# A head with its weights rounded in eight parts and its gates made in two halves, and VectorE's turn at the shared bank moved within its slot

### What does this kernel compute?

```python
xn = _layernorm(x, axis=-1)
s = _L0_attn_ref(xn, ...)                       # 16 heads, full softmax
# _L0_ffn_ref: shared expert + 15 routed experts, the best 3 of each token
weights = softmax(xn @ gW + gb)
topv, topi = top_k(weights, 3)
gated = (one_hot(topi, 15) * topv[..., None]).sum(axis=-2)
h = gelu(einsum('btd,edf->ebtf', xn, W1) + b1)
out = shared_expert(xn) + sum over e of gated[e] * (h[e] @ W2[e] + b2[e]) + xn
x = x + s * silu(out)
# _L1_attn_ref: causal, the 32 largest scores of each row, softmax over them
# _L1_ffn_ref: 8 experts, the best 2 of each token, tokens gathered by expert
```

### What does the change do?

The head rounds W1 in eight parts, two after each of the last four copies of turned tokens, and GpSimd takes each part's rest as it comes. The router's scores go to two banks, one for each half of the tokens; VectorE makes the gates half by half, and TensorE turns each half when it is ready. In the main block, VectorE does six and not five pieces of the search ahead of the first row maxima of a chunk. It serves the shared bank at the end of the slot in which TensorE fills it, and no longer after the next slot's row maxima, nor, where the last F frame of a chunk fills it in its last slot, after the pieces that open the X frames; in F and G frames the order of VectorE's work stays as it was.

```diff
-PIECES_X = 5
+PIECES_X = 6
...
+        W1_PARTS = 8
+        GATE_BANK = [0, 1, 3, 4, 5, 6, 7, 2]
+        def w1_part(n):
+            return slice(n * TILES0 * P // W1_PARTS, (n + 1) * TILES0 * P // W1_PARTS)
...
 (ScalarE, head: after each copy of a chunk of turned tokens)
-                act.wait_ge(stage_in[0], 16)
-                nc.scalar.activation(w1hi[:, :], raw[:, :], ACT.Copy).then_inc(split, 1)
+                    if q >= NCH - W1_PARTS // 2:
+                        act.wait_ge(stage_in[0], 16)
+                        for m in range(2):
+                            w = w1_part(2 * (q - NCH + W1_PARTS // 2) + m)
+                            nc.scalar.activation(w1hi[:, w], raw[:, w], ACT.Copy).then_inc(w1_rounded, 1)
...
-                act.wait_ge(lg_dif, 1)
-                nc.scalar.activation(ex[:, :, :], dif[:, :, :], ACT.Exp).then_inc(lg_exp, 1)
-                act.wait_ge(split, 2)
+                for half in range(2):
+                    h = slice(half * NT // 2, (half + 1) * NT // 2)
+                    act.wait_ge(lg_dif, half + 1)
+                    nc.scalar.activation(ex[:, h, :], dif[:, h, :], ACT.Exp).then_inc(lg_exp, 1)
+                act.wait_ge(split, W1_PARTS)
...
 (GpSimd, head)
-                pool.wait_ge(split, 1)
-                nc.gpsimd.tensor_tensor(w1lo[:, :], raw[:, :], w1hi[:, :].bitcast(F32), ALU.subtract
-                                        ).then_inc(split, 1)
+                for n in range(W1_PARTS):
+                    pool.wait_ge(w1_rounded, n + 1)
+                    w = w1_part(n)
+                    nc.gpsimd.tensor_tensor(w1lo[:, w], raw[:, w], w1hi[:, w].bitcast(F32), ALU.subtract
+                                            ).then_inc(split, 1)
...
 (VectorE, head: the whole chain of the gates, now inside)
+                for half in range(2):
+                    n0, n1 = half * NT // 2, (half + 1) * NT // 2
+                    h = slice(n0, n1)
+                    dve.wait_ge(scored1, half + 1)
+                    nc.vector.tensor_tensor(lg[:, h, 0:NE0],
+                                            ps[:, 3 - half, 0:NT // 2 * 16].rearrange("p (t e) -> p t e", e=16)[:, :, 0:NE0],
+                                            gb0[:, :].unsqueeze(1).broadcast_to([P, NT // 2, NE0]), ALU.add
+                                            ).then_inc(lg_ready, 1)
...
 (TensorE, head)
-                last.then_inc(scored1, 1)
-                pe.wait_ge(route, 4)
+                        if q - 1 in (NCH // 2, NCH):
+                            last.then_inc(scored1, 1)
...
                 for t in range(NT):
-                    last = nc.tensor.transpose(ps[0:16, t // 4, (t % 4) * P:(t % 4 + 1) * P],
+                    if t % (NT // 2) == 0:
+                        pe.wait_ge(route, 4 * (t // (NT // 2)) + 4)
+                    last = nc.tensor.transpose(ps[0:16, GATE_BANK[t // 4], (t % 4) * P:(t % 4 + 1) * P],
                                                gates[:, t, :], ident[:, :])
...
 (VectorE, main block, each slot)
-                        for name in behind:
-                            shared(name)
-                        behind = fr.has(k)
                         if fr.n is not None:
                             upto = max(done, -(-8 * (k + 1) // n_steps))
                             for piece in range(done, upto):
                                 search(fr.n, piece)
                             done = upto
                         if fr.kind == "X" and t % 2 == 0 and t + 2 < PAIRS0:
                             take_off(c, t // 2 + 1)
+                        for name in fr.has(k):
+                            shared(name)
```

More of the change, by code:

```diff
@@ L375, in build @@
         split = sem("split")
+        w1_rounded = sem("w1_rounded")
         up_done = sem("up_done")
@@ L496, in _ @@
                     nc.scalar.activation(cols_lo[:, m, :], cols[:, m, :], ACT.Copy, scale=parts[:, m:m + 1])
-                act.wait_ge(lg_dif, 1)
-                nc.scalar.activation(ex[:, :, :], dif[:, :, :], ACT.Exp).then_inc(lg_exp, 1)
-                act.wait_ge(split, 2)
+                for half in range(2):
[3 more added lines that the diff above has]
+                act.wait_ge(split, W1_PARTS)
                 for n in range(8):
                     act.wait_ge(turned, n + 1)
-                    last = nc.scalar.activation(gT[:, n * 512:(n + 1) * 512], ps[0:16, n, :], ACT.Copy)
+                    last = nc.scalar.activation(gT[:, n * 512:(n + 1) * 512], ps[0:16, GATE_BANK[n], :], ACT.Copy)
                 last.then_inc(kept, 1)
@@ L546, in _ @@
                                             rstd[:, t:t + 1], ALU.subtract, ALU.mult).then_inc(xn_ready, 1)
-                dve.wait_ge(scored1, 1)
                 dve.wait_ge(consts, 2)
                 dve.wait_ge(first_in, 16 * len(first_weights))
[L550 to L577, removed]
+                for half in range(2):
[6 more added lines that the diff above has]
+                                            ).then_inc(lg_ready, 1)
+                    dve.wait_ge(lg_ready, 2 * half + 1)
+                    for t in range(n0, n1):
+                        nc.vector.max(l8[:, t, :], lg[:, t, :]).then_inc(lg_max, 1)
+                    dve.wait_ge(lg_max, n1)
+                    nc.vector.tensor_tensor(dif[:, h, :], lg[:, h, 0:NE0],
+                                            l8[:, h, 0:1].broadcast_to([P, NT // 2, NE0]), ALU.subtract
+                                            ).then_inc(lg_dif, 1)
+                    nc.vector.tensor_copy(rep[:, h, 0:3], l8[:, h, 0:3]).then_inc(lg_ready, 1)
+                    dve.wait_ge(lg_ready, 2 * half + 2)
+                    for t in range(n0, n1):
+                        nc.vector.match_replace(lt[:, t, :], rep[:, t, :], lg[:, t, :], TAKEN).then_inc(lg_taken, 1)
+                    dve.wait_ge(lg_exp, half + 1)
+                    nc.vector.reduce_sum(ws[:, h], ex[:, h, :], AX_X).then_inc(route, 1)
+                    dve.wait_ge(route, 4 * half + 1)
+                    nc.vector.reciprocal(rw[:, h], ws[:, h]).then_inc(route, 1)
+                    dve.wait_ge(route, 4 * half + 2)
+                    dve.wait_ge(lg_taken, n1)
+                    nc.vector.scalar_tensor_tensor(out=dif[:, h, :], in0=lt[:, h, 0:NE0], scalar=IS_TAKEN,
+                                                   in1=ex[:, h, :], op0=ALU.is_lt, op1=ALU.mult
+                                                   ).then_inc(route, 1)
+                    dve.wait_ge(route, 4 * half + 3)
+                    nc.vector.tensor_tensor(gates[:, h, 0:NE0], dif[:, h, :],
+                                            rw[:, h].unsqueeze(2).broadcast_to([P, NT // 2, NE0]), ALU.mult
+                                            ).then_inc(route, 1)
@@ L595, in _ @@
                         for t in range((q - 2) * CT, (q - 1) * CT):
-                            last = nc.tensor.matmul(ps[:, 3, t * 16:t * 16 + NE0], xT[:, t * P:(t + 1) * P],
+                            half, m = divmod(t, NT // 2)
+                            last = nc.tensor.matmul(ps[:, 3 - half, m * 16:m * 16 + NE0], xT[:, t * P:(t + 1) * P],
                                                     gw0[:, :], start=True, stop=True)
-                last.then_inc(scored1, 1)
-                pe.wait_ge(route, 4)
+                        if q - 1 in (NCH // 2, NCH):
+                            last.then_inc(scored1, 1)
                 pe.wait_ge(consts, 2)
                 for t in range(NT):
-                    last = nc.tensor.transpose(ps[0:16, t // 4, (t % 4) * P:(t % 4 + 1) * P],
+                    if t % (NT // 2) == 0:
+                        pe.wait_ge(route, 4 * (t // (NT // 2)) + 4)
+                    last = nc.tensor.transpose(ps[0:16, GATE_BANK[t // 4], (t % 4) * P:(t % 4 + 1) * P],
                                                gates[:, t, :], ident[:, :])
@@ L1596, in _ @@
                             take_off(c, t // 2 + 1)
+                        for name in fr.has(k):
+                            shared(name)
                     if fr.kind == "X" and fr.last and c + 1 < NCH:
                         split_tokens(c + 1)
-                for name in behind + uses[-4:]:
+                for name in uses[-4:]:
                     shared(name)
```

### What does the profiler show before the change?

The page is one execution under the profiler, slowest core; times in us unless marked ns, Lnnn a source line. Parts: engine busy times, 40 slices in busy tenths (PEclk is TensorE's granted clock), DMA queues, the critical chain, the costliest instruction groups (busy, mean ns, idle before and its releaser), DMA issues.

```text
span 1947.6 us, 35797 instructions
## 1 busy us (share of the span) xinstructions
PE 1598.7 (82%) x11102; PEld 1052.2 (54%) x11102; DVE 1426.6 (73%) x6603; ACT 1353.7 (70%) x2652; POOL 912.0 (47%) x851
## 2 busy tenths in 40 slices
PE   4699998988998898898899899767989888897333
PEld 4455555655655655655565555554656566665222
DVE  5214879977987888887897887887867676769464
ACT  2356877876876887886787787536887778786433
POOL 2351742652562482381372365123554555555673
PEclk9999999999999999999999899857999999997555
DMA  4231121121130130220121112001222222210111
GB/s 160 56 129 34 54 94 29 51 102 24 41 118 18 40 114 12 50 100 32 40 66 76 29 51 102 5 12 55 77 71 66 76 66 77 72 61 29 37 47 30
DMA packets 42911, 116.89 MB, mean 60 GB/s; under 512 B 7426, under 2 KB 16403, under 8 KB 41939
## 3 DMA queue, kind: packets, MB, share of 16 engines
q1 hardware_dynamic: 27312, 74.87, 11.6%
q0 software_dynamic: 12928, 38.55, 6.2%
q10 hardware_dynamic: 2482, 1.19, 0.2%
HBM read 102.00 MB, written 46.66 MB: 76 GB/s over the span
## 4 chain that ended last, share of the span: by engine, by line
PE 38%; DVE 17%; ACT 15%; issue 13%; POOL 12%; DMA 0%; ACTq 0%; DVEq 0%; POOLq 0%
PE ps L821 6%; PE ps L809 6%; DVE xr L1352 5%; DVE top L1345 4%; DVE mx L1321 4%; ACT e L1138 4%; POOL w L1704 3%; POOL hb L1617 3%; PE ps L932 3%; PE ps L894 3%; PE ps L833 2%; PE ps L883 2%; PE ps L800 2%; POOL slots_x L1692 2%; PE ps L939 2%
## 5 line engine op out<-in xcount | busy, mean ns | idle before, releaser
L1617 POOL TENSOR_TENSOR hb<-hb,gate 128x512 f32<-128x512 f32 x240 | 309.5, 1299 | 235.3 <-ACT hb L1096 234.3
L1352 DVE MATCH_REPLACE8 xr<-top,xr 128x96 f32<-128x96 f32 (+6 forms) x1344 | 402.5, 307 | 0.0
L1345 DVE MAX8 top<-xr 128x8 f32<-128x96 f32 (+6 forms) x1344 | 355.8, 311 | 8.4 <-DVE att L1395 7.4
L809 PE MATMUL ps<-hb,w 128*128 128x512 f32 x544 | 280.6, 605 | 0.0
L1321 DVE TENSOR_REDUCE mx<-ps 128x2 f32<-128x512 f32 x256 | 164.1, 687 | 151.1 <-PE ps L883 147.2
L1741 POOL TENSOR_TENSOR q<-full,high 128x256 fp32r<-128x256 f32 x64 | 47.2, 737 | 417.8 <-ACT high L1193 414.1
L1359 DVE SCALAR_TENSOR_TENSOR e<-xr,e 128x448 f32<-128x448 f32 (+1 forms) x164 | 145.5, 887 | 123.7 <-ACT e L1138 120.8
L1096 ACT ACTIVATE hb<-ps,b 128x512 f32<-128x512 f32 x272 | 182.0, 683 | 55.8 <-PE ps L802 53.9
L903 PE MATMUL ps<-ident,e 128*128 128x128 f32 x768 | 134.6, 304 | 73.0 <-ACT pts L1159 54.0
L800 PE MATMUL ps<-xhi,w1hi 128*128 128x512 f32 x272 | 176.1, 648 | 16.7 <-ACT hb L1096 9.1
L1138 ACT ACTIVATE e<-ps,nm 128x32 f32<-128x32 f32 (+7 forms) x512 | 149.9, 386 | 7.8 <-DVE xr L1352 6.3
(11 more groups left out here) (245 smaller groups left out, 3722.4 us busy)
## 6 DMA issues: line engine op xcount, KB each, us to landing
gate<-gates_t SPq DMA_DIRECT2D x120, 256.0 KB, 3.2
raw<-in_w_dram SPq DMA_DIRECT2D x1, 2176.0 KB, 14.2
w<-in_w_dram SPq DMA_DIRECT2D x1, 2176.0 KB, 17.0
xall<-in_x_dram SPq DMA_DIRECT2D x4, 512.0 KB, 6.9
out_dram<-xall SPq DMA_DIRECT2D x8, 256.0 KB, 2.3
slots_x<-g,idx POOLq DMA_INDIRECT x64, 2.6
w<-slots_y,slots POOLq DMA_INDIRECT x64
wq<-in_wq_dram ACTq DMA_DIRECT2D x2, 256.0 KB
```

The costliest lines, as they stand in the source:

```text
L809: nc.tensor.matmul(ACC, w2[:, t, :], hb[:, t % HB, :], start=(t == 0), stop=False).then_inc(down_done, 1)
L1345: nc.vector.max(top, src).then_inc(top_found, 1)
L1352: nc.vector.match_replace(rest, top, src, TAKEN).then_inc(top_taken, 1)
L1617: nc.gpsimd.tensor_tensor(h, h, gate[:, e % 4, :], ALU.mult).then_inc(gated, 1)
```

### How long did it take before?

| | before |
|---|---|
| median of the timed runs | 1944.22 us |
| profiled execution, own time | 1949.71 us |
| its span in the profile | 1947.6 us |
| PE busy | 1598.7 us (82%) |
| DVE busy | 1426.6 us (73%) |
| ACT busy | 1353.7 us (70%) |
| POOL busy | 912.0 us (47%) |
| mean granted TensorE clock | 0.904 |
| chain that ended last | PE 38%, DVE 17%, ACT 15%, issue 13%, POOL 12% |

### What happened to the run time?

The edit hardly moved the run time (-0.21%).

The changed kernel took 1940.74 us (median of 12 runs, 1935.08 to 1944.01) against 1944.12 us before (12 runs, 1939.66 to 1948.9). The ratio is 0.9979, 95% interval 0.9970 to 0.9989: faster by 0.2%, or about 4 us. The forecast was 1932.1.

The account below looks back on a forecast made before the run. The prediction took the head to hang on one chain: router scores, VectorE's gates, TensorE's turning. Taking 11.6 for the head and 0.5 for the search piece from 1944.2 gave 1932.1 us, between 1927.5 and 1937.5.

Parts of the forecast that it names:

- The head's chain is taken apart and saves 11.6: Head: gates made by halves end at 48.3 instead of 58.3 (10 us), turning saves 2.6, minus 1 for GpSimd: net 11.6.
- GpSimd's parts hold VectorE's operations, at a price of 1 us: Head: GpSimd's eight parts may hold each normalisation and first-half gate operation on VectorE for up to one part: minus 1.
- The shared bank's reordering acts in X frames alone, for few outputs: nothing: Main block: serving the shared bank in a new order touches only X frames and few outputs, so no gain or loss.
- VectorE sat idle there for 4.08 ..., so it fits: Main block, before the first row maxima: a search piece of 1.3 fits VectorE's 4.08 idle; gain 0.5 over seven chunks.
- The way to the other side: Head gains only 8, and the piece delays the maxima at six other X starts, about 10: 1946; slower given 0.02.

### Why the prediction failed in the main block and held in the head

The cause of the outcome: the change is two changes. The head's part gains 10.9 us (with it alone the kernel took 1934.3 us, ratio 0.9944), and the main block's part loses 7.2 (with it alone 1952.5 us, ratio 1.0037). Together that is 3.7 us, the 0.2% that was measured. The main block's part loses because VectorE comes late to row maxima that TensorE waits for: at the starts of chunks 3 and 6 TensorE stands still for 2.36 us each, and with the new head and the main block's part at these two starts alone the kernel took 1943.0 us (ratio 0.9982). The forecast had the first at 11.6 and the second at a gain of 0.5, so it expected 1932.1 us and the time came out at 1940.7, above its range.

**The head's chain is taken apart and saves 11.6: the mechanism held, the size within what the timed runs can tell.** The 5.93 us subtraction had been held by GpSimd's single pass, the first half's gates were made beside the remaining scores, and half of the turning was hidden. In timed runs the head's part is worth 10.9 us (interval 8.4 to 13.4). The profiled run of the changed kernel shows 13.0, with the main block's first matmul at 57.88 instead of 70.84, and that is in part luck: TensorE was at its full clock there during two early chunks of scores (0.96 us for a chunk of four tiles, 1.73 for the later ones), so that the last scores ended at 39.3. In the four other profiled runs with the whole new head and some of the main block's part it was not, the last scores ended at about 43.0, and that matmul stands at 60.05 to 61.00, 9.8 to 10.8 earlier than before the change.

**GpSimd's parts hold VectorE's operations, at a price of 1 us: right in kind, too small.** Four normalisations took 4.96 us instead of 1.11 while the parts ran, 0.96 more for each, where a part takes about 1.3, and the last transposes with all scores behind them came later by it. In the changed kernel's profile the gates were turned by 50.7 us, even ahead of the forecast (63.5 - 11.6 = 51.9), but that is the luck of the clock again. In the four profiled runs without it they were turned by 52.9 to 53.8. In the one of them with five opening pieces the last scores ended at 43.0 instead of 41.5, VectorE was free for the second half only at 43.7, where the forecast had 42, and turning that half took 3.6 where it had 2.6. So the head's forecast was too high by about 1 to 2 us in these traces. The Trainium skill, page "SBUF — State Buffer", section "Who interferes with whom", says that a VectorE instruction with two SBUF inputs contends with a GpSimd instruction that reads SBUF, that a copy or tensor_scalar can too, and that the later one blocks until the other is through. By that rule, the trace agrees: subtraction 1.00 instead of 0.41, copy 1.32 instead of 0.18, and the addition, which reads PSUM, 0.40 in both halves. In the profiled run with five opening pieces the first half's subtraction and copy fell into a pause between two of GpSimd's parts (38.07 to 39.28), and took 0.41 and 0.18.

**"The shared bank's reordering acts in X frames alone, for few outputs: nothing": this step failed.** Few outputs are moved, but four of them across a frame boundary. In chunks 3 and 6 the output is filled in the last slot before the X frames. Served at once, it makes VectorE wait 0.90 us for TensorE's turns, and five or six pieces of the search, whose data had long been there, stand behind that wait. In chunks 2 and 5 it is filled in the last X slot, and the split of the next chunk's tokens then stands behind a wait of 2.53 us, where it had run ahead of one: TensorE waited 1.17 us for it at the end of each of these two chunks. Moving a wait is not moving work: VectorE's busy time is all but unchanged (1426.6 and 1430.5 us), and what counts is what stands behind the wait in its queue. The Trainium skill, page "PSUM — Partial Sum Buffer", section "Engine vs sequencer instructions", calls VectorE's queue strict FIFO. By that rule, the trace agrees: the five MAX8 that open the search in chunk 3 begin 2.40 us after the selection ahead of them (563.42 to 565.82), where it was 0.52 before (570.64 to 571.16), though TensorE had their scores ready.

**"VectorE sat idle there for 4.08 ..., so it fits": this step failed too.** It said that a sixth piece of the search, put ahead of the first row maxima of a chunk, fits into VectorE's idle time. The row was from chunk 5, and the step took it for all seven. The idle time ahead of the first maxima was 4.1 us in chunks 2 and 5, 2.1 in 4 and 7, and 0.2 in chunks 1, 3 and 6. In the first four the piece of 1.2 to 1.4 us delayed nothing, in the last three it came in front of TensorE. At chunks 3 and 6 both faults fall together, and TensorE stands still for 2.36 us each time. That these two starts are enough for the loss was shown: with the new head and the main block's part only there, the kernel took 1943.0 us (ratio 0.9982), as slow as with all of it; with that part everywhere except at frame boundaries, and the sixth piece only where there had been idle time, it took 1936.7 (0.9954). The gain of 0.5 that was forecast for the piece is not seen there: the head's part without it stands at 0.9944.

**The way to the other side** that was named, the piece in front of the maxima at six of seven starts for 10 us and a head that gains only 8, had the right mechanism at the wrong number of places, three; the serving order was not in it. What came true, a change within 0.3%, had been given a chance of 0.08, and a slower kernel 0.02: far too low for a mechanism that one more row of the trace would have shown.

**What stays open.** How the loss divides between the sixth piece and the serving order: with five pieces and the new order the kernel took 1942.3 us, with six and the old one 1939.7, neither clearly different from both together. At the starts of chunks 3 and 6 TensorE's waits were 0.99 and 1.00 in the first and 2.09 and 1.30 in the second, but the first also kept the two waits of 1.17 at the ends of chunks 2 and 5, and the timed runs do not separate the two. And why two waits of 2.35 us cost 7.4 (the intervals allow about 4 to 11). In the profiles, the stretches from the last result of chunk 3's experts to that of chunk 4's, and from chunk 6's to chunk 7's, took 156.5 and 155.8 us with the two starts alone and 153.1 and 153.4 with the head alone, 5.9 more in all. With the whole change they took 155.9 and 155.8 at granted clocks within 0.01 of the head's alone, so there the clock does not explain the difference. These stretches vary for other reasons too: in the kernel before, without such a wait but at a granted clock of 0.95, they took 155.9 and 156.2. In the kernel with the two starts the first stretch had a granted clock of 0.96 against 0.98, and whether a lower clock behind the wait adds to its cost is not shown.

### What carries over to other kernels?

Before an operation is moved ahead of a wait, or a wait ahead of operations, look at every place that it comes to stand, and above all at those where one stage ends and the next begins; one row from one place is no measure of seven. On an engine that works its queue in order, a wait belongs behind all work that is ready, and filling idle time is worth it only in those repetitions that have it. When a change bundles two parts, price each by itself, as the gain of one can hide the loss of the other.

### What did the runs show of the hardware?

TensorE's clock in the head differs between executions, though what it did before is the same up to that point (twelve transposes, 2.05 and 1.12 us). In two of eight profiled runs, those of the changed kernel and of the head's part alone, the eight matmuls of a chunk's scores took 1.14 or 1.04 us in the first chunk, 0.96 in the next two and 1.73 afterwards; the granted clock over the scores reads 0.62 there, with the lower level, 1.2 GHz, from 27.5 us on. With five opening pieces all chunks took 1.73, the time of the lower level, although the record of the granted clock reads 1.00 over that stretch, so in these traces durations are the surer sign this early. Against the runs without it, the start of the main block came 2 to 3 us earlier.

Eight GpSimd instructions back to back did not shut VectorE out: they took 10.57 us instead of 9.35 for one, and the durations fit VectorE getting one operation in between each two: each of its four normalisations took 1.24 us instead of 0.28, where a part and what comes between take 1.32.
